# A four-layer network on one core: last depthwise result made on the upper partitions with Gelu by chunks, border memsets, an interleaved feed-forward tail, ten constant matmuls

## The chip, the core and the metric

The kernel runs on one core of a Trainium2 chip. The metric is device time in microseconds (us), median over runs. TensorE (PE) runs at one of two clock levels, 1.2 and 2.4 GHz; the profile gives the level that was granted as a share of the higher one (0.50 and 1.00).

## What is computed

The input is two images of 64 channels by 48 x 48 pixels. It goes through four layers, one after the other; both images lie side by side on the 128 partitions of one tile, `stream` (image 0 on partitions 0 to 63, image 1 on 64 to 127).

```python
x = _L0_conv_ref(x, ...)      # local attention, 7 x 7 windows
x = _L1_conv_ref(x, ...)      # below
x = _L2_conv_ref(x, ...)      # below
x = _L3_conv_ref(x, ...)      # mamba: projections, selective scan, group norm

def _L1_conv_ref(x, ...):
    res = x
    for _ in range(3):
        res = _unit(res, ...) # prelu(conv1x1) three times, softmax(q k) v over 2304 pixels,
                              # then gelu(conv3x3(att) + bc)
    return x + res

def _L2_conv_ref(x, ...):
    x = x + attention_over_channels(layernorm(x))
    return x + ffn(layernorm(x))
def _ffn(xn):                 # 64 -> 256 channels, depthwise 3x3, gelu, 256 -> 64
```

## The kernel before, in words

The program is five functions in a row (local_attention, full_attention, channel_attention, feed_forward, mamba). Each has one or more blocks, and at the end of a block all engines wait for one another. Inside a block every engine has its own list of instructions, in the order in which it is written, and waits on semaphores. The 2304 pixels are cut into NCH = 6 chunks of CH = 384 pixels, which is 8 rows of 48.

**full_attention** (L644 on) runs PASSES = 6 passes, three units for each of two images, image p % 2 in pass p. A pass has 54 steps; the lists of all engines follow one table of steps (ITERS), and `side_plan` says at which step a pass's extra work, the jobs, is done. A job `("conv", p, c)` is chunk c of the 3 x 3 convolution that ends pass p. PE makes it by nine matmuls (L859) whose output has two halves: partitions 0 to 63 and 64 to 127 of a PSUM bank hold the parts that must be added. ACT copies the upper half into `tmp` (L974), DVE adds the lower half to it and writes `y[0:64]` (L1105). After the sixth chunk ACT applies Gelu to `y[0:64]` in one instruction of 2304 elements (L995), and SP's queue sends a DMA that copies `y[0:64]` to `y[64:128]` (L1146), because the next pass wants both copies. For the last pass, image 1, DVE waits for that DMA and adds `y[64:128]` to `stream[64:128]` (L1135). The convolution of the last pass stands in the last steps, where no attention work is left: chunks 3, 4 and 5 come after the last attention chunk has been turned back (L963, L1092). `att`, the padded image (50 x 50) that the convolution reads, is zeroed whole by POOL at the start of the stage (L1216).

**channel_attention** begins with a LayerNorm (class at L1237): PE makes means (L1265), DVE subtracts (L1278), ACT squares (L1298), PE makes variances (L1270), DVE turns them, takes reciprocals and scales, and ACT writes the result (L1305).

**feed_forward** (L1427 on) has its own LayerNorm of the same kind. Ahead of it DVE makes six 128 x 128 diagonal matrices (L1570), and POOL zeroes `hid`, three padded images of 50 x 50 (L1450). Then there are four tiles (two images by two halves of the 256 channels), 24 chunks in all. For each: PE expands 64 channels to 128 (L1481, weights of 64 rows), ACT copies the result into `hid` (L1529), PE makes three of the nine taps of the depthwise convolution by diagonal matrices (L1491, weights of 128 rows), ACT and POOL make three (L1538, L1459 to L1467), DVE the last three and the sum (L1589, L1594), ACT applies Gelu (L1548). `contract` brings 256 channels back to 64 (L1502, PE) and `add` puts that into `stream` (L1578, DVE). For image 0 they are woven into the third tile; for image 1 all six come behind the fourth tile. An output bank of `contract` is one of two, so `contract` of a chunk waits for `add` of the chunk two before.

**mamba** opens with PE projections of `stream` (L1661, weights of 64 rows), which ACT copies out (L1693).

Some places already have constant matmuls, 128 x 512, whose result nobody reads: L352, L610 and L760.

## Time and profile before

| what | us |
|---|---|
| median of 3 runs | 1767.3 |
| lowest and highest of them | 1764.55 and 1768.41 |
| the profiled execution, its own time | 1764.17 |
| its span, first to last instruction | 1762.4 |

Over the span PE is busy for 86%, DVE for 72%, ACT for 58% and POOL for 57%, and the mean granted clock is 0.908 of the higher level. The profile is one execution. A line of its timeline has the start in us from the span's start, the busy time, engine, line, operation, output and inputs with their shapes, how many instructions were merged (x), and in brackets how long the engine sat idle before it and who ended that. Lines merge instructions that follow one another closely, so the time of a merged line is that of all of them. One matmul of 32-bit numbers appears as two records.

### The profile page before, as it was taken

Reading aid. Unit: us, or ns where it says so; the run is one execution under the profiler, and the core shown is the slowest. Engines: PE = TensorE matmul, PEld = TensorE weight load, DVE = VectorE, ACT = ScalarE, POOL = GpSimd, SP = SyncE. Lnnn points to the kernel's source line nnn. Section 1 sums busy time; section 2 is a strip of 40 time slices with the busy share of each in tenths; the row PEclk is TensorE's granted clock in tenths of the full one; section 3 lists DMA queues with packets and bytes.
Section 4 is the critical chain, followed back from the end, with each engine's and each line's share of the span. In section 5 each row is a group of like instructions: output and inputs, shape, how many; then the busy total and the mean of one; then the engine's idle time right before and its main releaser. Section 6 shows DMA issues by size and latency. Waiting matters only on the chain. (4 is left out here: it accounts for less than half of the span.)

```text
span 1762.4 us, 22180 instructions
## 1 busy us (share of the span) xinstructions
PE 1521.5 (86%) x7236; PEld 1186.4 (67%) x7236; DVE 1272.6 (72%) x1922; ACT 1029.8 (58%) x1590; POOL 1004.5 (57%) x770
## 2 busy tenths in 40 slices
PE   6999999989999998999899989866997747777776
PEld 4886788978888898889788988743443224444542
DVE  5886778768767776777677768345574579989985
ACT  2335667667776776666667767521643655545554
POOL 5114688569748865875687567401692025655552
PEclk9999999989998998999899989978896659989898
DMA  2100000000000000000000000000000000000000
GB/s 58 30 0 1 1 1 1 1 14 1 1 15 1 1 1 14 1 1 1 14 1 1 1 14 1 1 14 0 1 0 1 1 0 1 0 1 1 0 1 27
DMA packets 7878, 9.85 MB, mean 6 GB/s; under 512 B 6224, under 2 KB 6496, under 8 KB 7264
## 3 DMA queue, kind: packets, MB, share of 16 engines
q1 hardware_dynamic: 7504, 7.01, 2.0%
q10 hardware_dynamic: 272, 1.55, 0.3%
q8 instruction: 54, 0.88, 0.2%
q14 instruction: 48, 0.39, 0.1%
HBM read 2.33 MB, written 1.18 MB: 2 GB/s over the span
## 5 line engine op out<-in xcount | busy, mean ns | idle before, releaser
L1163 POOL TENSOR_TENSOR hsum<-hsum,hi 128x768 f32<-128x768 f32 x252 | 463.1, 1838 | 113.1 <-ACT hi L948 80.9
L1074 DVE TENSOR_TENSOR lo<-PS,hi 128x768 fp32r<-128x768 f32 x324 | 308.4, 952 | 125.9 <-ACT hi L948 124.1
L1059 DVE TENSOR_REDUCE kmx<-PS 128x1 f32<-128x512 f32 (+1 forms) x540 | 331.7, 631 | 35.6 <-PE PS L778 31.9
L938 ACT ACTIVATE PS<-PS 128x768 f32<-128x768 f32 x324 | 258.6, 798 | 74.1 <-PE PS L805 74.1
L948 ACT CAST hi<-PS 128x768 fp32r<-128x768 f32 x324 | 259.1, 800 | 10.0
L804 PE MATMUL PS<-q_hl,k_hh 128*128 128x384 f32 x648 | 237.6, 367 | 27.6 <-DVE lo L1074 26.3
L1913 POOL TENSOR_TENSOR hc<-h,cs 128x768 f32<-128x768 f32 x96 | 175.3, 1826 | 130.4 <-DVE h L1874 127.8
L821 PE MATMUL PS<-hi,vw 128*128 128x384 f32 x648 | 226.3, 349 | 0.0
L822 PE MATMUL PS<-lo,vw 128*128 128x384 f32 x648 | 226.0, 349 | 0.0
L805 PE MATMUL PS<-q_hm,k_l 65*128 65x384 f32 x648 | 225.8, 348 | 0.0
L778 PE MATMUL PS<-k_hh,q_hl 128*128 128x512 f32 (+1 forms) x540 | 217.9, 404 | 3.1 <-DVE full L1113 2.3
L1874 DVE TENSOR_TENSOR_SCAN h<-PS,last,dbx 128x768 f32<-128x768 f32 x96 | 174.3, 1816 | 8.0 <-ACT PS L1839 6.7
L1807 PE MATMUL PS<-hc,ident 128*128 128x384 f32 x384 | 152.3, 523 | 12.5 <-DVE yt L1879 10.8
L804 PEld LDWEIGHTS PS<-q_hl,k_hh 128*128 128x128 f32 x648 | 128.5, 198 | 49.2 <-DVE lo L1074 40.0
L1839 ACT ACTIVATE PS<-dt,amat 128x768 f32<-128x768 f32 x96 | 87.0, 906 | 91.7 <-DVE h L1874 91.7
L822 PEld LDWEIGHTS PS<-lo,vw 128*128 128x128 f32 x648 | 127.5, 197 | 9.0
L1789 PE MATMUL PS<-bc,hot_r 128*128 128x384 f32 x192 | 63.6, 416 | 79.1 <-DVE dbx L1863 59.5
L805 PEld LDWEIGHTS PS<-q_hm,k_l 65*128 65x128 f32 x648 | 128.5, 198 | 3.5
L821 PEld LDWEIGHTS PS<-hi,vw 128*128 128x128 f32 x648 | 128.3, 198 | 0.2 <-DVE lo L1074 0.2
L1163 POOL TENSOR_TENSOR hsum<-hi 128x768 f32<-128x768 f32 x36 | 65.4, 1816 | 100.0 <-ACT hi L948 80.0
L778 PEld LDWEIGHTS PS<-k_hh,q_hl 128*128 128x128 f32 x540 | 106.3, 197 | 23.4 <-DVE full L1113 10.8
L1807 PEld LDWEIGHTS PS<-hc,ident 128*128 128x128 f32 x384 | 77.4, 206 | 44.9 <-issue 19.1
(326 smaller groups left out, 2778.2 us busy)
## 6 DMA issues: line engine op xcount, KB each, us to landing
y<-y SPq DMA_DIRECT2D x6, 576.0 KB, 4.4
stream<-in_x ACTq DMA_DIRECT2D x1, 1152.0 KB
out<-res SPq DMA_DIRECT2D x3, 384.0 KB, 2.3
q<-qk_h SPq DMA_DIRECT2D x8, 45.6 KB
q<-qk_l SPq DMA_DIRECT2D x8, 45.6 KB
nat_conv<-in_L_conv_wc SPq DMA_DIRECT2D x2, 144.0 KB
k<-qk_h ACTq DMA_DIRECT2D x4, 45.6 KB
k<-qk_l ACTq DMA_DIRECT2D x4, 45.6 KB
```

Of the source, the lines that this page charges most:

```text
L778: pe.matmul(PS[:, bank(("key", g, j)), 0:at.stop - at.start], q_hl[b][:, q], k_hh[b][:, at], start=True, stop=True).then_inc(S["kmm"], 1)
L804: pe.matmul(o, k_hh[b][:, t], q_hl[b][:, chunk(c)], start=True, stop=False)
L805: mm = pe.matmul(o, k_l1[b][:, t], q_hm[:, g % 2, :], start=False, stop=True)
L821: pe.matmul(PS[:, BANK_O, 0:CH], vt[b][:, at:at + P], hi[:, n % NHI, h, :], start=first, stop=last)
L822: mm = pe.matmul(PS[:, BANK_O + 1, 0:CH], vt[b][:, at + C:at + C + P], lo[:, n % NLO, h, :], start=first, stop=last)
L938: act.activation(ps, ps, ACT.Exp).then_inc(S["pos"], 1)
L948: act.copy(hi[:, n % NHI, :, :], PS[:, BANK_S[n % 2]:BANK_S[n % 2] + 2, 0:CH]).then_inc(S["hi"], 1)
L1059: dve.tensor_reduce(kmx[:, g % 2, t, w:w + 1], PS[:, bank(("key", g, j)), 0:min(512, N - 512 * w)], AX.X, ALU.max).then_inc(S["kred"], 1)
L1074: dve.tensor_tensor(lo[:, n % NLO, :, :], PS[:, BANK_S[n % 2]:BANK_S[n % 2] + 2, 0:CH], hi[:, n % NHI, :, :].bitcast(F32), ALU.subtract).t ...
L1163: pool.tensor_tensor(hsum[:, g % 2], before, hi[:, n % NHI].bitcast(F32), ALU.add).then_inc(S["acc"], 1)
L1807: mm = pe.matmul(PS[:, BANK_Y + j, 0:CH], ident[:], hc[:, s % NB, j * CH:(j + 1) * CH], start=(s == 0), stop=(s == DS - 1))
L1913: pool.tensor_tensor(hc[:, s % NB, :], h[:, s % NB, :], cs[:, s % NB, :], ALU.mult).then_inc(s_hc, 1)
```

## The change

Five things are done.

- The last pass's convolution swaps its halves (`halves`): ACT copies the lower half of the bank into the upper partitions of `tmp`, and DVE adds on the upper partitions, so that the sum is written to `y[64:128]` directly. The DMA of the last pass is left out.
- The last pass's Gelu and the sum with `stream` go by chunks: chunks 0 to 2 together as soon as the last attention chunk has been summed, chunks 3, 4 and 5 each by itself (`last_gelu`, `last_add`), and the jobs of chunks 4 and 5 on ACT and DVE move behind the table of steps to stand between them.
- `att` and `hid` get zeros on their borders alone, by four memsets each, in place of one whole memset.
- The six contractions of image 1 begin inside the fourth feed-forward tile, three chunks behind its taps, and their sums four chunks behind (`contract(1, c - 3)`, `add(1, c - 4)`).
- Ten constant matmuls: six 128 x 512 behind the LayerNorm of the feed-forward (HOLD_LN), four behind its last contraction (HOLD_END).

```diff
+HOLD_LN, HOLD_END = 6, 4
+SOON = 3
...
-        tmp = sb("tmp1", [C, 2, CH])
+        tmp = sb("tmp1", [P, 2, CH])
...
+        LAST = [("conv", PASSES - 1, c) for c in range(SOON, NCH)]
+        def halves(p):
+            low, high = slice(0, C), slice(C, P)
+            return (high, low) if p == PASSES - 1 else (low, high)
...
-                        act.copy(tmp[:, n % 2, :], PS[C:P, bank(j), 0:CH]).then_inc(S["ctmp"], 1)
+                        own, other = halves(p)
+                        act.copy(tmp[own, n % 2, :], PS[other, bank(j), 0:CH]).then_inc(S["ctmp"], 1)
...
+                def last_gelu(a, b):
+                    at = slice(a * CH, b * CH)
+                    act.wait_ge(S["ycp"], NCH * (PASSES - 1) + b)
+                    act.activation(y[C:P, at], y[C:P, at], ACT.Gelu, bias=T["bc"][C:P]).then_inc(S["lgelu"], 1)
...
                     for j in JOBS.get(i, []):
-                        side(j)
+                        if j not in LAST[1:]:
+                            side(j)
                     if ended(i, 0) is not None:
                         sums(ended(i, 0))
+                    if ended(i, 0) == GROUPS - 1:
+                        last_gelu(0, SOON)
...
-                gelu(PASSES - 1)
+                for c in range(SOON, NCH):
+                    if c + 1 < NCH:
+                        side(("conv", PASSES - 1, c + 1))
+                    last_gelu(c, c + 1)
...
+                def last_add(a, b, n):
+                    at = slice(a * CH, b * CH)
+                    dve.wait_ge(S["lgelu"], n)
+                    dve.tensor_tensor(stream[C:P, at], stream[C:P, at], y[C:P, at], ALU.add)
...
-                last = slice((PASSES - 1) % B * C, ((PASSES - 1) % B + 1) * C)
-                dve.wait_ge(S["ydup"], 16 * PASSES)
-                dve.tensor_tensor(stream[last, :], stream[last, :], y[last, :], ALU.add)
+                last_add(0, SOON, 1)
+                for c in range(SOON, NCH):
+                    if c + 1 < NCH:
+                        side(("conv", PASSES - 1, c + 1))
+                    last_add(c, c + 1, c + 2 - SOON)
...
-                for p in range(PASSES):
+                for p in range(PASSES - 1):
                     sp.wait_ge(S["gelu"], p + 1)
                     sp.dma_start(y[C:P, :], y[0:C, :]).then_inc(S["ydup"], 16)
...
-                    pool.memset(att[b][:].bitcast(F32), 0.0)
+                    for edge in (0, A1 - 1):
+                        pool.memset(att[b][:, edge, :].bitcast(F32), 0.0)
+                        pool.memset(att[b][:, 1:A1 - 1, edge:edge + 1].bitcast(F32), 0.0)
...
-                pool.memset(hid[:], 0.0).then_inc(S["zero"], 1)
+                for edge in (0, A1 - 1):
+                    pool.memset(hid[:, :, edge, :], 0.0).then_inc(S["zero"], 1)
+                    pool.memset(hid[:, :, 1:A1 - 1, edge:edge + 1], 0.0).then_inc(S["zero"], 1)
...
                 ln.pe(pe)
+                for _ in range(HOLD_LN):
+                    pe.matmul(PS[:, 7, :], ident[:], stream[:, 0:512], start=True, stop=True)
...
                             contract(0, c)
-                for c in range(NCH):
+                        if i == 3 and c >= 3:
+                            contract(1, c - 3)
+                for c in range(NCH - 3, NCH):
                     contract(1, c)
+                for _ in range(HOLD_END):
+                    pe.matmul(PS[:, 7, :], ident[:], act_h[:, 0, 0:512], start=True, stop=True)
...
                             add(0, NCH - 1)
-                for c in range(NCH):
+                        if i == 3 and c >= 4:
+                            add(1, c - 4)
+                for c in range(NCH - 4, NCH):
                     add(1, c)
```

ScalarE at the end of full_attention, from the last sums to the barrier. `tmp` is the copied half, `osum` the attention sums, `attn` the padded image, `y` the result of the convolution. Before:

```order
L954 COPY osum<-PS 128x768
L963 CAST attn<-PS 64x8x48
L974 COPY tmp<-PS 64x384 x3
L995 ACT_TABLE_LOAD
L995 ACTIVATE y<-y,bc 64x2304
L756 UNCONDITIONAL_BRANCH
```

and with the change:

```order
L962 COPY osum<-PS 128x768
L1005 ACT_TABLE_LOAD
L1005 ACTIVATE y<-y,bc 64x1152
L971 CAST attn<-PS 64x8x48
L983 COPY tmp<-PS 64x384 x2
L1005 ACTIVATE y<-y,bc 64x384
L983 COPY tmp<-PS 64x384
L1005 ACTIVATE y<-y,bc 64x384 x2
L764 UNCONDITIONAL_BRANCH
```

The table load and the Gelu of chunks 0 to 2 have moved ahead of the cast of the last attention chunk, and the Gelus of the last three chunks stand between the copies of `tmp`, with one table load in all.

VectorE at the same place. `y<-PS,tmp` is the sum of the two halves, `stream<-stream,y` the sum with the input. Before:

```order
L1092 TENSOR_TENSOR attn<-PS,attn 64x8x48
L1105 TENSOR_TENSOR y<-PS,tmp 64x384 x3
L1135 TENSOR_TENSOR stream<-stream,y 64x2304
L756 UNCONDITIONAL_BRANCH
L1375 UNCONDITIONAL_BRANCH
```

and with the change:

```order
L1112 TENSOR_TENSOR attn<-PS,attn 64x8x48
L1126 TENSOR_TENSOR y<-PS,tmp 64x384
L1140 TENSOR_TENSOR stream<-stream,y 64x1152
L1126 TENSOR_TENSOR y<-PS,tmp 64x384
L1140 TENSOR_TENSOR stream<-stream,y 64x384
L1126 TENSOR_TENSOR y<-PS,tmp 64x384
L1140 TENSOR_TENSOR stream<-stream,y 64x384 x2
L764 UNCONDITIONAL_BRANCH
```

The sum with `stream`, one instruction at the end before, now follows the chunks; behind the last `y` stand the two last pieces of it.

TensorE at the end of feed_forward and the first matmuls of mamba. `hid,diag` are the three taps of a chunk, `act_h,wout` a contraction, `xnf,win` an expansion, `stream,win` mamba's first projections. Before:

```order
L1481 MATMUL PS<-xnf,win 128x384
L1491 MATMUL PS<-hid,diag 128x384 x3
L1502 MATMUL PS<-act_h,wout 64x384 x2
L1491 MATMUL PS<-hid,diag 128x384 x18
L1502 MATMUL PS<-act_h,wout 64x384 x12
L1447 UNCONDITIONAL_BRANCH
L1654 UNCONDITIONAL_BRANCH
L1661 MATMUL PS<-stream,win 128x384 x18
```

and with the change:

```order
L1526 MATMUL PS<-hid,diag 128x384 x12
L1537 MATMUL PS<-act_h,wout 64x384 x2
L1526 MATMUL PS<-hid,diag 128x384 x3
L1537 MATMUL PS<-act_h,wout 64x384 x2
L1526 MATMUL PS<-hid,diag 128x384 x3
L1537 MATMUL PS<-act_h,wout 64x384 x8
L1558 MATMUL PS<-act_h,ident 128x512 x4
L1478 UNCONDITIONAL_BRANCH
L1695 UNCONDITIONAL_BRANCH
L1702 MATMUL PS<-stream,win 128x384 x18
```

Two of the six contractions now stand between the taps of the last chunks, four behind them, and the four constant matmuls stand between the last contraction and the barrier.

## Rows read from the trace of the kernel before

**Rows 1.** Timeline of ACT, end of full_attention (start, busy us, instruction, [idle <- who ended it])

```profile
1134.55 0.47 ACT L963 CAST attn<-PS 64x384 fp32r<-64x384 f32 x1 [4.51 <-PE PS L845]
...
1141.14 1.28 ACT L995 ACT_TABLE_LOAD   x1
1142.44 2.21 ACT L995 ACTIVATE y<-y,bc 64x2304 f32<-64x2304 f32 x1
```

**Rows 2.** Timeline of DVE, end of full_attention

```profile
1141.16 0.55 DVE L1105 TENSOR_TENSOR y<-PS,tmp 64x384 f32<-64x384 f32 x1 [1.08 <-ACT tmp L974]
...
1149.13 2.56 DVE L1135 TENSOR_TENSOR stream<-stream,y 64x2304 f32<-64x2304 f32 x1 [7.42 <-DMA y<-y]
```

**Rows 3.** Timeline of PE, end of full_attention and first LayerNorm

```profile
1134.17 6.45 PE L859 MATMUL PS<-attn,conv_w 128*128 128x384 f32 x27
...
1152.66 6.83 PE L1265 MATMUL PS<-stream,ones 128*128 128x384 f32 x12 [12.05 <-PEq L122]
```

**Rows 4.** Timeline of ACT in mamba, an activation of 128 x 384 with a bias

```profile
1374.54 0.58 ACT L1708 ACTIVATE conv<-PS,bdt 128x384 f32<-128x384 f32 x1 [0.85 <-PE PS L1684]
```

**Rows 5.** Timeline of POOL, start of feed_forward

```profile
1211.72 6.35 POOL L1450 MEMSET hid<- 128x7500 f32 x1 [84.02 <-POOLq L122]
```

**Rows 6.** Timeline of DVE, end of channel_attention and start of feed_forward

```profile
1209.49 0.56 DVE L1409 TENSOR_TENSOR stream<-stream,PS 128x384 f32<-128x384 f32 x1 [0.22 <-PE PS L1372]
...
1211.76 7.23 DVE L1570 TENSOR_SCALAR diag<-ident,wdw 128x128 f32<-128x128 f32 x6 [0.93 <-PEq L122]
1218.92 0.54 DVE L1278 TENSOR_TENSOR xcf<-stream,PS 128x384 f32<-128x384 f32 x1
...
1224.04 0.55 DVE L1278 TENSOR_TENSOR xcf<-stream,PS 128x384 f32<-128x384 f32 x1 [0.28 <-PE PS L1265]
```

**Rows 7.** Line L1570 alone (ns min/median/max, then first and last start)

```profile
L1570 DVE TENSOR_SCALAR diag<-ident,wdw x6: 268/274/6382, 1211.8 to 1218.7; 128x128 f32<-128x128 f32 x6
```

**Rows 8.** Line L1216 alone, the other whole memset

```profile
L1216 POOL MEMSET attn<- x2: 2184/2186/2188, 169.4 to 171.5; 128x2500 f32 x2
```

**Rows 9.** Stretches: busy us of PE, PEld, DVE, ACT, POOL; granted clock; DMA

```profile
1211.70:1215.60 3.90, 1.53 (x4) 0.68 (x4) 3.84 (x2) 0.00 (x0) 3.88 (x1) 1.00 0.00 0
1234.30:1243.70 9.40, 8.86 (x14) 4.19 (x14) 1.54 (x4) 5.58 (x11) 0.00 (x0) 0.50 0.00 0
1302.00:1321.00 19.00, 19.00 (x57) 9.75 (x56) 14.96 (x28) 9.76 (x20) 17.29 (x17) 1.00 0.00 0
1330.10:1335.00 4.90, 4.83 (x8) 1.90 (x9) 0.96 (x2) 0.00 (x0) 0.00 (x0) 0.50 0.00 0
1341.90:1354.50 12.60, 12.60 (x24) 5.93 (x22) 7.26 (x5) 5.18 (x11) 2.02 (x1) 0.50 0.00 1
```

**Rows 10.** Timeline of PE, first expansions of the feed-forward

```profile
1234.39 2.90 PE L1481 MATMUL PS<-xnf,win 64*128 64x384 f32 x4 [5.79 <-ACT xnf L1305]
```

**Rows 11.** Timeline of ACT, a copy of the first feed-forward tile

```profile
1243.23 0.48 ACT L1529 COPY hid<-PS 128x384 f32<-128x384 f32 x1 [0.80 <-PE PS L1481]
```

**Rows 12.** Line L1459 alone, POOL's first instruction of each feed-forward chunk

```profile
L1459 POOL TENSOR_SCALAR part<-hid,wdw x24: 1239/1242/1254, 1243.8 to 1325.2; 128x384 f32<-128x384 f32 x24
```

**Rows 13.** Timeline of DVE, end of feed_forward

```profile
1328.87 0.57 DVE L1594 TENSOR_TENSOR PS<-PS,part 128x384 f32<-128x384 f32 x1 [1.10 <-POOL part L1467]
...
1338.00 0.56 DVE L1578 TENSOR_TENSOR stream<-stream,PS 64x384 f32<-64x384 f32 x1 [0.73 <-PE PS L1502]
```

**Rows 14.** Timeline of PE, end of feed_forward and start of mamba

```profile
1330.17 7.79 PE L1502 MATMUL PS<-act_h,wout 128*64 128x384 f32 x16 [5.93 <-DVE stream L1578]
1339.44 1.52 PE L1661 MATMUL PS<-stream,win 64*128 64x384 f32 x4 [1.47 <-PEq L122]
```

**Rows 15.** Line L760 alone, constant matmuls, two records each

```profile
L760 PE MATMUL PS<-stream,ident x16: 592/592/667, 140.5 to 147.0; 128*128 128x512 f32 x16
```

**Rows 16.** Timeline of PE, then of ACT, around a barrier behind constant matmuls

```profile
136.54 2.99 PE L610 MATMUL PS<-stream,ident 128*128 128x512 f32 x6
...
140.47 0.93 ACT L998 CAST x_hl<-stream 64x384 fp32r<-64x384 f32 x2 [3.56 <-PEq L122]
```

More of the change, by code:

```diff
@@ L682, in full_attention @@
                   "fold", "inv", "att_q", "xt", "att_hi", "att_lo",
-                  "jmm", "jneg", "jfull", "jhi", "jlo", "cmm", "ctmp", "ycp", "gelu", "ydup", "xlo", "res"):
+                  "jmm", "jneg", "jfull", "jhi", "jlo", "cmm", "ctmp", "ycp", "gelu", "lgelu", "ydup", "xlo", "res"):
             S[n] = sem("l1_" + n)
@@ L1104, in side @@
                                 dve.wait_ge(S["res"], 1)
-                        dve.tensor_tensor(y[0:C, chunk(c)], PS[0:C, bank(j), 0:CH], tmp[:, n % 2, :], ALU.add
+                        own, _ = halves(p)
+                        dve.tensor_tensor(y[own, chunk(c)], PS[own, bank(j), 0:CH], tmp[own, n % 2, :], ALU.add
                                           ).then_inc(S["ycp"], 1)
@@ L1122, in _ @@
                     for j in JOBS.get(i - 1, []):
-                        side(j)
+                        if j not in LAST[1:]:
+                            side(j)
                     if ended(i, 2) is not None:
@@ L1523, in _ @@
                 ln.act(act)
-                act.wait_ge(S["zero"], 1)
+                act.wait_ge(S["zero"], 4)
                 def copy(i, c):
```

## The prediction, written before the change was run

> **What bounds the kernel now.** I read the granted clock and the busy shares of the whole span first, then the timeline at the four places that the change touches, then the clock by stretches. The steps of full attention, the loop of the feed-forward and the scan are not touched, so what counts is the seams between stages, where one engine works and the others wait.
>
> At the end of full attention the last convolution takes TensorE until about 1140.6 [rows 3]. Then everything is a chain: the last sum of halves ends at 1141.71 [rows 2], ScalarE loads a table and makes one Gelu [rows 1], a DMA copies the result, and VectorE, idle for 7.42, adds it until 1149.13 + 2.56 = 1151.69 [rows 2]. TensorE has stood idle for 12.05 when the LayerNorm begins [rows 3].
>
> At the start of the feed-forward the reader is to see one long instruction among short ones: of six diagonals five take about 0.27 and one 6.38 [rows 7]. It began with POOL's memset of 6.35 and ended with it, at 1218.1 [rows 5, 6]: VectorE could not run it beside the memset. The LayerNorm, whose first subtraction stands behind, starts at 1218.92 [rows 6]. Later the loop is paced by POOL: 24 chunks start from 1243.8 to 1325.2, so (1325.2 - 1243.8) / 23 = 3.54 each [rows 12], with TensorE at full clock [rows 9]. Behind the last chunk, which ends at 1329.44 [rows 13], four contractions remain, at half clock until 1335 [rows 9, 14], and mamba's first matmul comes at 1339.44 [rows 14].
>
> **The change part by part.** The profiled execution took 1764.17; the median of the runs is 1767.3, so it is 3.1 below that.
>
> *Tail of full attention.* The Gelu of chunks 0 to 2 costs between half of 2.21 and all of it, plus a table load of 1.28: 2.4 to 3.5. It lies in ScalarE's idle 4.51 ahead of the last cast [rows 1]; if that cover were gone, this would come behind the last chunk. Their sum, half of 2.56, lies with one sum of halves (0.55) and chunk 3's sum between the ends of chunks 3 and 5, two pitches of 0.55 + 1.08 = 1.63 [rows 2]: 1.28 + 0.55 + 0.56 = 2.4 of 2.7. On the path, behind the last sum of halves at 1141.71, stand one Gelu of 384 and one sum of 384. The Gelu is bounded below by 0.47, the cast of the same shape [rows 1], above by 0.58, which has a bias as it has [rows 4], and I take that; the sum is 0.56 [rows 13]. With waits that makes 1142.9 in place of 1151.69: **-8.8**, ends -9.3 and -8.3. The DMA left out was the last on SP's queue; nothing stood behind it. The LayerNorm now starts after about 3.3 of TensorE idle; its means took 6.83 at low pace [rows 3], and 6 x (0.56 + 0.22) = 4.7 is the pace of full clock [rows 6]. I count **0**, ends 0 and -2.1, since an idle stretch of 5.93 also left the clock at half [rows 9, 14].
>
> *Borders of the attention images.* POOL loses two memsets of 2.19 [rows 8] and gains eight short ones. Behind them stand only the convolution's weights, first used after a whole pass: **0**, no end, as the pass covers it.
>
> *Borders of the hidden image.* From 7500 elements in 6.35 and 2500 in 2.19 [rows 5, 8], one element costs 0.83 ns and an instruction 0.11, so a border of 150 or 144 costs 0.23 and four 0.94. The six diagonals then end between 0.27 + 0.85 and 0.94 + 0.27 + 0.85 after 1211.76, where 0.85 is 7.23 - 6.38, the other five [rows 6, 7]. TensorE has the first means by then (1.53 for two chunks [rows 9]). So the first subtraction moves from 1218.92 to between 1213.0 and 1213.9: **-5.4**, ends -5.9 and -5.0. What is late next is the pace of the six subtractions: now 1218.92 to 1224.59, 5.67 [rows 6]; without the long idle the clock, full until 1215.6 [rows 9], should stay, and the pace is 5 x 0.78 + 0.56 = 4.46 [rows 6]: **-1.2**, ends -1.6 and 0.
>
> *Six constant matmuls.* Sixteen records start over 6.5 [rows 15], 0.43 each, so one matmul is 0.87 and six 5.2. They fit into the idle 5.79 ahead of the first expansion [rows 10]; at half clock they take 10.4 and hold it up by 4.6. What can they give? Chunks 2 to 5 of the first tile now come every 0.48 + 0.80 = 1.28 [rows 11] at half clock [rows 9]; at full clock 0.64 each, 2.6 in all, and POOL's loop starts that much earlier. But TensorE's projections in mamba, also with weights of 64 rows, kept it busy 12.60 of 12.60 at 0.50 [rows 9], having begun at full clock. So I expect the clock to fall again soon after the constants end: **-0.3**, ends -3 and 0. The Trainium skill (TensorE: Matmul & The Clock Gate, Part 1, What's actually happening) has "the default state is throttled, and activity releases the throttle"; by that rule back-to-back expansions would stay at 2.4 GHz and this term would be -2.6. The row on mamba speaks against it.
>
> *Feed-forward tail.* Three contractions are left behind the last chunk where there were four; the third, which waits for a sum behind the fifth chunk, lies in POOL's 3.54. They can start at about 1330.0 instead of 1330.17. Twelve records at 0.61 (4.83 / 8 [rows 9]) end at 1337.4, at full clock (0.33) at 1334. The clock came up 4.9 after the contractions began; one now comes some 3.5 earlier, so I take a rise at 1333.2 and an end at 1335.5, against 1330.17 + 7.79 = 1337.96 [rows 14]: -2.5, ends -4 and -0.5. Taps queued behind a woven contraction wait for a Gelu, but TensorE runs ahead of POOL there. Then four constants: 4 x 0.87 = 3.45, half a microsecond of it beside the last sum. That a barrier waits for such matmuls is shown where they stand already: they end at 139.53, and ScalarE, idle for 3.56, goes on at 140.47 [rows 16]. So the end is 1338.95, and mamba's first matmul 0.9 later, at 1339.85 against 1339.44: +0.4. Its projections may have full clock a little longer: -0.4, ends -1.3 and 0. Together **0**, ends -2.5 and +3.5 (constants at half clock).
>
> **Sum.** -8.8 - 5.4 - 1.2 - 0.3 + 0 = -15.7. From 1764.17 that is 1748.5, from the median 1751.6; I give **1750.0**, between them.
>
> **The rivals.**
>
> 1. *The clock is held.* Expansions and mamba's projections stay at full clock. In mamba 12.60 at half clock [rows 9] hold nine or ten chunks of 1.28; at 0.78 each that is some 5.0 less, and the expansions give 2.3 more: 1742.7. For it: constants end just ahead of both. Against it: the busy 12.60 at 0.50.
> 2. *The constants cost.* The clock is at half when they run: +4.6 ahead of the expansions, +3.5 at the end, the subtractions' 1.2 and 2.0 of the contractions lost: 1761.3. Against it: the matmuls ahead of the six end at full clock.
> 3. *The borders don't free VectorE.* If strided zeros cost as much as whole ones, or VectorE waits as long, 5.4 and 1.2 are lost: 1756.6. Against it: POOL's cost goes by elements in two rows.
> 4. *Slower: the loop loses its clock.* At half clock a feed-forward chunk asks TensorE for eight records of 0.64, two of expansion and six of taps, 5.1 against POOL's 3.54, so each such chunk costs 1.6. Thirteen of the 24 (20.8) would eat the 17.3 that 1750.0 stands below the median and the bound of no change; with all it would be some 1788. It would take an earlier, differently phased start that never lifts the clock. Against it: TensorE is busy 19.00 of 19.00 in that loop at 1.00 [rows 9].
>
> **How the numbers follow.** My forecast 0.71, rival 1 0.12, rival 2 0.08, rival 3 0.05, rival 4 0.04. A measurement of this kernel can tell about 0.2%, 3.5. Forecast, rivals 1 and 3 and three quarters of rival 2 are faster by more: 0.94; a quarter of rival 2, if its costs add up a little further, is within: 0.02; rival 4 is slower: 0.04. The range takes in the ends of the terms (some -22 and -9 from either base), rival 3, and part of rivals 1 and 2: 1741 to 1757.
>
> **What would show it.** In the profile after: the last sum with the input ends some 2.3 behind the end of the last convolution, with one table load and no DMA; six diagonals of 0.27 and a first subtraction about 2 after the stage's start; expansions of the first tile still mostly at 0.50; three contractions and four constants behind the last chunk, and mamba about 10.4 after that chunk's end, as before (1339.44 - 1329.44 = 10.0). It is wrong if a diagonal still takes microseconds, if the expansions run at 1.00, if a table load stands between the chunks' Gelus, or if POOL's 3.54 changes.

## The result and the profile after

The median fell from 1765.92 us (four runs, 1759.59 to 1768.41) to 1738.33 us (four runs, 1729.85 to 1741.62). The four before are the three known ahead of the prediction and one more. The ratio is 0.9851 with a 95% interval of 0.9814 to 0.9889: 20 to 33 us faster. The prediction, 1750.0 with a range of 1741 to 1757, is too slow, and the median lies below its range. The profiled execution after took 1736.72, its span 1735.0, against 1762.4 before.

Cut at instructions that both traces have, the 27.4 us between the two spans come from these stretches (starts and ends from the timelines; the stretch "to the last copy of its first half" ends when ScalarE has copied out the twelfth of mamba's first projections):

| stretch | before | after | difference | predicted |
|---|---|---|---|---|
| start to the last copy of attention sums | 1130.04 | 1126.31 | -3.73 | 0 |
| to the LayerNorm's first matmul | 22.62 | 13.89 | -8.73 | -8.8 |
| to the first diagonal of the feed-forward | 59.10 | 57.97 | -1.13 | 0 |
| to the first subtraction | 7.16 | 1.52 | -5.64 | -5.4 |
| to the first expansion | 15.47 | 14.11 | -1.36 | -1.2 |
| to POOL's first step | 9.42 | 8.28 | -1.14 | -0.3 |
| to the end of the last depthwise chunk | 85.63 | 84.84 | -0.79 | in the line above |
| to mamba's first matmul | 10.00 | 9.27 | -0.73 | +0.4, with -2.5 among its terms |
| to the last copy of its first half | 14.67 | 9.89 | -4.78 | -0.4 |
| to the end | 408.29 | 408.92 | +0.63 | 0 |

Two places went as worked out. At the end of full attention, ScalarE's timeline shows one table load ahead of the cast, and one short Gelu behind each of the last sums; it answers to [rows 1]:

```profile
1126.32 1.28 ACT L1005 ACT_TABLE_LOAD   x1
1127.62 1.25 ACT L1005 ACTIVATE y<-y,bc 64x1152 f32<-64x1152 f32 x1
1130.73 0.47 ACT L971 CAST attn<-PS 64x384 fp32r<-64x384 f32 x1 [1.86 <-PE PS L853]
...
1137.29 1.33 ACT L1005 ACTIVATE y<-y,bc 64x384 f32<-64x384 f32 x2
```

The reader is to see that the chain of [rows 1, 2] behind the last convolution (load, Gelu of 2304, DMA, sum of 2304) has shrunk to a Gelu and a sum of 384. On VectorE (first two rows) that sum starts at 1138.65 and ends the stage. At the start of the feed-forward (last two rows) the six diagonals take 1.59 together, where one of them alone took 6.38 [rows 7]:

```profile
1137.41 0.56 DVE L1126 TENSOR_TENSOR y<-PS,tmp 64x384 f32<-64x384 f32 x1 [0.53 <-ACT tmp L983]
...
1138.65 0.56 DVE L1140 TENSOR_TENSOR stream<-stream,y 64x384 f32<-64x384 f32 x1 [0.17 <-ACT y L1005]
...
1198.17 1.59 DVE L1609 TENSOR_SCALAR diag<-ident,wdw 128x128 f32<-128x128 f32 x6 [0.91 <-PEq L124]
1199.69 0.54 DVE L1309 TENSOR_TENSOR xcf<-stream,PS 128x384 f32<-128x384 f32 x1
```

POOL's memsets beside them cost 0.22 to 0.51, against 6.35 in [rows 5]:

```profile
1198.13 0.22 POOL L1482 MEMSET hid<- 128x150 f32 x1 [74.12 <-POOLq L124]
...
1198.72 0.51 POOL L1483 MEMSET hid<- 128x144 f32 x1
```

The place that went otherwise is TensorE's. From its timeline, the LayerNorm after 3.33 of idle, the six constants and the expansions, then the contractions, the four constants and mamba's projections, and ScalarE's last copy of them:

```profile
1140.20 6.07 PE L1296 MATMUL PS<-stream,ones 128*128 128x384 f32 x12 [3.33 <-PEq L124]
...
1207.84 5.31 PE L1506 MATMUL PS<-stream,ident 128*128 128x512 f32 x12
...
1213.80 1.52 PE L1516 MATMUL PS<-xnf,win 64*128 64x384 f32 x4 [0.66 <-ACT xnf L1336]
...
1217.16 5.59 PE L1516 MATMUL PS<-xnf,win 64*128 64x384 f32 x10 [1.83 <-ACT hid L1568]
...
1307.65 4.06 PE L1537 MATMUL PS<-act_h,wout 128*64 128x384 f32 x12 [2.03 <-DVE stream L1617]
1311.64 3.70 PE L1558 MATMUL PS<-act_h,ident 128*128 128x512 f32 x8
1316.19 1.52 PE L1702 MATMUL PS<-stream,win 64*128 64x384 f32 x4 [0.85 <-PEq L124]
1318.09 8.12 PE L1702 MATMUL PS<-stream,win 64*128 64x384 f32 x24 [0.37 <-ACT xh L1734]
...
1325.60 0.48 ACT L1734 COPY xh<-PS 128x384 f32<-128x384 f32 x1 [0.17 <-PE PS L1702]
```

The four constants hold the barrier up: the last sum ends at 1311.75 + 0.56 = 1312.31, mamba comes 3.88 later. But the projections then run one record every 8.12 / 24 = 0.34, which is full clock. Busy times by stretch say the same (TensorE's busy time is the second figure, the granted clock the third from the end):

```profile
1218.00:1222.00 4.00, 3.98 (x9) 1.72 (x7) 0.00 (x0) 1.92 (x4) 0.00 (x0) 0.60 0.01 2
...
1307.60:1316.00 8.40, 7.69 (x20) 3.00 (x20) 2.05 (x4) 0.00 (x0) 0.00 (x0) 1.00 0.00 0
1316.00:1326.00 10.00, 9.44 (x28) 4.08 (x28) 8.34 (x5) 6.97 (x14) 4.18 (x5) 1.00 0.00 1
1330.00:1340.00 10.00, 9.56 (x15) 4.11 (x16) 2.96 (x6) 3.65 (x8) 0.00 (x0) 0.58 0.00 0
```

Before, the same projections were busy 12.60 of 12.60 at 0.50 [rows 9]. That row starts 2.5 us behind mamba's first matmul; the stretch just ahead of it, from that matmul on, had full clock before the change too:

```profile
1339.44:1341.90 2.46, 2.09 (x6) 1.07 (x7) 1.44 (x2) 2.21 (x4) 2.12 (x5) 1.00 0.00 0
```

So the change did not bring mamba to full clock; it kept it there. The expansions, as forecast, lose the clock: two at full pace, then 0.60 from 1218.

The first line of the table, -3.73, lies where nothing was changed. It arises in local attention, between 36 and 56 us. Before:

```profile
36.00:46.00 10.00, 8.60 (x40) 8.06 (x39) 5.86 (x18) 2.80 (x8) 1.20 (x5) 0.60 0.52 69
46.00:56.00 10.00, 10.00 (x63) 9.60 (x63) 6.88 (x25) 2.83 (x8) 1.36 (x6) 0.72 0.19 30
```

and after:

```profile
36.00:46.00 10.00, 8.50 (x56) 7.77 (x56) 7.41 (x25) 3.84 (x11) 1.49 (x6) 0.83 0.50 68
46.00:56.00 10.00, 9.66 (x77) 8.50 (x75) 8.56 (x30) 3.21 (x10) 1.44 (x6) 1.00 0.18 29
```

The same work, and in both the clock falls near 38 us, but it is full again near 41 after and near 52 before.

### The profile page after: what moved, and what is told of

The parts are those of the page before. It is cut to its first block and busy times, and to the rows that moved or that the text cites. A ratio compares the mean times of both kernels' runs of the same rounds, so it can differ in the third digit from the quotient of the medians.

```text
span 1735.0 us, 22234 instructions
## 1 busy us (share of the span) xinstructions
PE 1514.0 (87%) x7256; PEld 1179.0 (68%) x7256; DVE 1266.4 (73%) x1925; ACT 1030.3 (59%) x1593; POOL 995.4 (57%) x779
```

## The experiments

All are edits of the changed kernel. The theory after seeing the result (A in most): three of the clock terms were too small, mamba's above all, since projections with weights of 64 rows can keep full clock. Its rival is the prediction's own sum: constants and weaving are worth 0.3. Since the time up to the last copy of attention sums differs from execution to execution (1119.0 to 1138.9 in the sixteen profiles taken), the stages are read from one profile each, and the times carry their interval. By their times alone only 4, 5 and 6 stand mostly apart from the changed kernel (0.9852 in experiment 1); for the others a verdict rests on the stages of one execution.

**1. The same kernel again.** No edit.

> The changed kernel once more, unaltered. Theory A (the 3.9 us gained in local attention between 36 and 51 us are the clock's own variation from execution to execution, as the change does not touch that stage): the granted clock comes back at another moment than 41 us in this execution, so the stretch may cost up to 3.9 more; time 1730 to 1742. Theory B (the shorter instruction stream shifts something there for good): the clock is back near 41 us again and the offset of 3.9 stays. In mamba both expect the twelve first projections at full clock again (last copy some 10 us behind mamba's first matmul).

1733.74 us, ratio 0.9852 (0.9821 to 0.9884). The local stretch was the one of before, to the hundredth in the clock:

```profile
36.00:46.00 10.00, 8.60 (x40) 8.08 (x40) 5.88 (x19) 2.80 (x8) 1.22 (x5) 0.60 0.51 69
46.00:56.00 10.00, 10.00 (x64) 9.61 (x63) 6.89 (x24) 2.83 (x8) 1.34 (x6) 0.72 0.20 30
```

So those 3.73 are no effect of the change: theory A. In the next kernel the stretch stood at 1.00 throughout. Mamba's first half again took 9.89.

**2. Without the four constants.**

```diff
-HOLD_LN, HOLD_END = 6, 4
+HOLD_LN, HOLD_END = 6, 0
```

> The changed kernel without the four constant matmuls behind the feed-forward. Theory A (those four carry the clock into mamba): the barrier comes when the last sum is done, some 3.0 us earlier (constants end at 1315.34, the last sum at 1312.31), but the first projections fall to half clock, and the last copy of the first half comes 14.7 us behind mamba's first matmul in place of 9.9, +4.8: in all +1.8, about 1740. Theory B (the contractions, twelve records at full clock, carry it already): the 3.0 are saved and the 9.9 stays: about 1735.

1736.56 us, ratio 0.9873 (0.9836 to 0.9911). By stage it is theory A: 0.87 from the last sum to mamba's first matmul in place of 3.88, and 14.15 in place of 9.89 for the first half, +1.25 in all. Three stretches of its trace: contractions, mamba's first 2 us, the projections after:

```profile
1303.10:1310.20 7.10, 5.75 (x12) 2.03 (x12) 2.69 (x5) 0.48 (x1) 0.00 (x0) 0.76 0.00 0
1311.00:1313.00 2.00, 1.62 (x5) 0.75 (x5) 0.97 (x2) 1.99 (x4) 1.67 (x5) 1.00 0.00 0
1314.00:1325.00 11.00, 11.00 (x22) 5.47 (x20) 6.38 (x4) 4.49 (x10) 1.49 (x1) 0.51 0.00 1
```

Mamba begins at full clock, loses it 3 us later and is at half for the 11 us of the last row, although TensorE is then busy throughout.

**3. Without the six constants.**

```diff
-HOLD_LN, HOLD_END = 6, 4
+HOLD_LN, HOLD_END = 0, 4
```

> The changed kernel without the six constant matmuls ahead of the expansions. Theory A (they keep the clock for the first expansions only): from the first expansion to POOL's first step 9.4 us as before the change in place of 8.3, +1.1: about 1739.5. Theory B (the LayerNorm's own matmuls, now without the long idle, keep the clock as well): 8.3 stays, 0: 1738. Theory C: the clock comes back later in the loop too, at 1.28 a chunk more, up to +5.

1738.13 us, ratio 0.9876 (0.9843 to 0.9909). Theory A and a little of C: 9.43 from the first expansion to POOL's first step (8.28 with them), and the loop 85.32 in place of 84.84. The six are worth 1.15 + 0.48 = 1.6, not 0.3; mamba's 9.88 does not need them.

**4. The contractions behind the loop again**, four constants kept.

```diff
-                        if i == 3 and c >= 3:
-                            contract(1, c - 3)
-                for c in range(NCH - 3, NCH):
+                for c in range(NCH):
                     contract(1, c)
...
-                        if i == 3 and c >= 4:
-                            add(1, c - 4)
-                for c in range(NCH - 4, NCH):
+                for c in range(NCH):
                     add(1, c)
```

> The changed kernel with the six contractions of the second image behind the loop again, the four constants still behind them. Theory A (woven contractions keep TensorE warm, so that the last ones run at full clock): without them the contractions start at half clock; from the last chunk's end to mamba's first matmul 12 to 13 us (10.0 before the change and 2 to 3 of constants) in place of 9.3: +3, about 1741. Theory B (the clock is full there anyway): the whole row of contractions is 24 records at 0.32 in place of 12, less the idle that they have, +1 to +1.5: about 1739.5. Mamba's first projections at full clock in both.

1745.99 us, ratio 0.9910 (0.9879 to 0.9941). From the last chunk to mamba 12.36 in place of 9.27 to 10.96, as theory A has it. But neither theory had the rest: with the four constants in place, mamba began at full clock and lost it some 2 us later, and the first half took 14.92.

```profile
1321.90:1323.90 2.00, 1.63 (x5) 0.75 (x6) 0.98 (x2) 1.99 (x4) 1.66 (x5) 1.00 0.00 0
1325.00:1336.00 11.00, 11.00 (x22) 5.70 (x21) 6.26 (x4) 4.32 (x9) 1.37 (x1) 0.50 0.00 1
```

So constants ahead of the barrier are not enough by themselves.

**5. Only the tail of full attention and the borders.** The edits of 4, and both counts of constants 0.

> Only the tail of full attention and the borders stay in; the six contractions are behind the loop again and there are no constant matmuls of the change. Theory A (the rest of the change acts by TensorE's clock and is worth several us): first expansion to POOL's first step 9.4 us (8.1 to 8.3 in the changed kernel), the loop 0.4 longer, last chunk to mamba's first matmul 10.0 (9.3 to 11.0), mamba's first half projected 14.2 to 14.9 behind its first matmul (9.9): some 6 us above the changed kernel, about 1740 to 1744. Theory B (the prediction's sum: constants and weaving are worth 0.3): within 1 of the changed kernel, 1734 to 1739. Both: 13.9 from the last copy of the attention's sums to the LayerNorm and 1.5 from the diagonals to the first subtraction.

1744.32 us, ratio 0.9901 (0.9867 to 0.9936): theory A. The stages are those foretold: 13.90 and 1.52 as in the changed kernel; 9.44, a loop of 85.41, 10.03 and 14.62 as before the change. The ratio makes 17 us of 1761.02, near the -8.8, -5.4 and -1.2 that the prediction gave to these parts; what it put at -0.3 and 0 is the rest.

**6. Both sets of images set to zero whole.**

```diff
-                for edge in (0, A1 - 1):
-                    pool.memset(hid[:, :, edge, :], 0.0).then_inc(S["zero"], 1)
-                    pool.memset(hid[:, :, 1:A1 - 1, edge:edge + 1], 0.0).then_inc(S["zero"], 1)
+                pool.memset(hid[:], 0.0).then_inc(S["zero"], 1)
```

and the same for `att`.

> The changed kernel with both sets of images set to zero whole again (attention images and hidden image). Theory A (VectorE's diagonals and the memset of the hidden image can't run side by side; the attention's images cost nothing): first diagonal to first subtraction 7.1 in place of 1.5, the six subtractions 1.4 slower or equal, 5.6 to 7.0 in all, 1740 to 1745; the start of full attention unchanged. Theory B (the diagonals waited for something else): 1.5 stays and the time too. Theory C: POOL's two memsets of 2.19 hold up the first convolution as well: up to 4 more at the start of full attention.

1745.38 us, ratio 0.9910 (0.9882 to 0.9939): theory A. VectorE's diagonals, POOL's memset beside them:

```profile
1199.43 7.22 DVE L1605 TENSOR_SCALAR diag<-ident,wdw 128x128 f32<-128x128 f32 x6 [0.91 <-PEq L124]
...
1199.39 6.35 POOL L1479 MEMSET hid<- 128x7500 f32 x1 [74.05 <-POOLq L124]
```

7.16 to the first subtraction as before the change, and 16.83 from there to the first expansion in place of 14.11, as TensorE idled 6.23 behind the second mean and ran the next 10.2 us at a mean clock of 0.70. That second cost, 2.72, is larger than theory A had it (1.4 or equal). The last copy of attention sums, at 1127.65, stands within the spread of the others, so `att` costs nothing that can be seen. The Trainium skill states (SBUF — State Buffer, Who interferes with whom) that a VectorE `tensor_scalar` in a mode with two ports and a GpSimd instruction shut each other out for a whole instruction. That agrees with these rows, 7.22 beside one memset of 6.35 and 1.59 beside four short ones; in which mode the diagonals ran, no row shows.

**7. Two constants ahead of the last three contractions, none behind them.**

```diff
-HOLD_LN, HOLD_END = 6, 4
+HOLD_LN, HOLD_END = 6, 0
...
+                for _ in range(2):
+                    pe.matmul(PS[:, 0, :], ident[:], act_h[:, 0, 0:512], start=True, stop=True)
                 for c in range(NCH - 3, NCH):
                     contract(1, c)
```

> The changed kernel with two constant matmuls ahead of the last three contractions, in TensorE's idle 2.0 us there, and none behind them. Theory A (busy time ahead of the contractions holds the clock through them and into mamba): last chunk to the last sum 5.4 (5.4 to 7.1 in the changed kernel), then 0.9 to mamba's first matmul in place of 3.9, and its first projections stay at full clock, 9.9: 3 to 4.5 us below the changed kernel, about 1731 to 1734. Theory B (only busy time right ahead of the barrier counts): contractions at full clock, but the projections fall to half, 14.2 to 14.9: +1.3 to +2 or, with the contractions' 0 to 1.7, about the same time.

1735.60 us, ratio 0.9875 (0.9839 to 0.9912): theory B. The contractions ran at full clock (5.39 to the last sum), the barrier at 0.88, and the projections took 15.22.

**8. Two constants behind the first two expansions.**

```diff
                     expand(0, c)
+                    if c == 1:
+                        for _ in range(2):
+                            pe.matmul(PS[:, 7, :], ident[:], stream[:, 0:512], start=True, stop=True)
```

> The changed kernel with two more constant matmuls behind the first two expansions, in TensorE's idle 1.8 us there. Theory A (the clock falls at 1219 because TensorE stood idle for 1.8 us while ScalarE finished the LayerNorm's outputs): expansions 3 to 6 now come every 0.64 in place of 1.28, and POOL's loop starts 6 us behind the first expansion in place of 8.1 to 8.3: 2.2 less, about 1732 to 1736. Theory B (expansions with weights of 64 rows don't hold the clock): they fall to 1.28 as before, 0, or +0.5 if the constants hold up the third expansion.

1737.18 us, ratio 0.9867 (0.9831 to 0.9903). In the trace the mechanism is theory A's, at half its size: ten records in 3.93 at full clock, where the changed kernel needed 5.59.

```profile
1213.48 1.98 PE L1546 MATMUL PS<-stream,ident 128*128 128x512 f32 x4
1215.39 3.93 PE L1516 MATMUL PS<-xnf,win 64*128 64x384 f32 x10
```

POOL's first step came 7.08 behind the first expansion, 1.2 earlier and not 2.2, as the changed kernel had part of these ten records at full clock already. The same two constants gave 7.09 in 11 and 12 too, so with the 1.83 of idle filled the expansions kept the clock in three profiles of three: it is the idle that loses it, not their weights of 64 rows.

**9. Two constants ahead of the barrier in place of four.** `HOLD_END = 2`.

> The changed kernel with two constant matmuls behind the feed-forward in place of four. Theory A (any busy time right ahead of the barrier carries the clock over it): from the last sum to mamba's first matmul 2.1 us in place of 3.9, the first half still projected in 9.9: 1.7 less, about 1734. Theory B (it takes the length of four): the clock falls some 2 us behind mamba's first matmul, 14.2 to 15.2 in place of 9.9: +2.5 to +3.5, about 1739 to 1740.

1740.47 us, ratio 0.9873 (0.9834 to 0.9911). By stage theory A: 2.17 and 9.88, the clock full in the profiled execution. The median does not bear it out: A gave about 1734, and 1740 is what theory B gave. As 12 shows the same code with the clock lost, the six executions may have been of both kinds; that is not on record.

```profile
1323.70:1325.70 2.00, 1.58 (x5) 0.73 (x5) 0.93 (x2) 1.98 (x4) 1.65 (x5) 1.00 0.00 0
1326.50:1333.50 7.00, 7.00 (x23) 2.82 (x21) 6.61 (x4) 4.67 (x10) 1.73 (x1) 1.00 0.01 1
```

**10. None ahead of the barrier, two behind mamba's first two projections.**

```diff
                         project(n, 0, "xh_mm", "xh", 0)
+                        if n == 1:
+                            for _ in range(2):
+                                pe.matmul(PS[:, 6, :], ident[:], stream[:, 0:512], start=True, stop=True)
```

with `HOLD_END = 0`.

> The changed kernel without constants behind the feed-forward, but with two behind mamba's first two projections, where TensorE waits 0.4 us for ScalarE. Theory A (the clock falls in mamba because of the idle stretches on both sides of its first two projections, and filling the second is enough): 0.9 from the last sum to mamba's first matmul in place of 3.9, the first half projected in 10.3 to 11.3 in place of 9.9: 1.6 to 2.6 less, about 1733. Theory B (the idle stretch at the barrier alone lets it fall): 15 to 16 in place of 9.9, +2 to +3, about 1739.

1732.83 us, ratio 0.9837 (0.9804 to 0.9870). Theory A: 0.87 and 11.36, the clock full; the two constants are on the path there and make the half 1.5 longer than 9.88. Without them (2) it was 0.87 and 14.15.

```profile
1322.60:1324.60 2.00, 2.00 (x6) 0.94 (x7) 0.98 (x2) 1.99 (x4) 1.66 (x5) 1.00 0.00 0
1325.50:1333.50 8.00, 8.00 (x25) 3.40 (x24) 6.19 (x4) 4.37 (x10) 1.57 (x1) 1.00 0.00 1
```

**11. The edit of 8, and four constants ahead of mamba's second projections of the first image.**

```diff
+                        if b == 0:
+                            for _ in range(4):
+                                pe.matmul(PS[:, 7, :], ident[:], stream[:, 0:512], start=True, stop=True)
                         for n in image:
                             project(n, 1, "z_mm", "sz", 2)
```

> The changed kernel with two constant matmuls behind the first two expansions (the kernel of that experiment again) and four ahead of mamba's second projections of the first image, in TensorE's idle 3.7 us there. Theory A (the clock falls wherever TensorE waits for some microseconds, and busy time in the wait keeps it): 1.1 from the expansions as measured alone, and the four projections of the second half that are left come every 0.64 in place of 1.28, -2.6, with up to 2 more from what follows at full clock: 3.7 to 5.7 less, about 1730 to 1734. Theory B (projections with weights of 64 rows lose the clock also behind constants): -1.1 alone, about 1736.

1733.98 us, ratio 0.9837 (0.9801 to 0.9874). Theory A: 7.09 at the expansions, the second projections at full clock, and from the last copy of mamba's first half to the last instruction on `dtx` 71.89 in place of 74.92 to 75.40 in the kernels of 1 to 10, 3.3 less than the 75.17 of the changed kernel's profile.

```profile
1331.41 3.70 PE L1714 MATMUL PS<-stream,ident 128*128 128x512 f32 x8
1335.04 4.53 PE L1705 MATMUL PS<-stream,win 64*128 64x384 f32 x12
```

Stage by stage this version is 1.2 + 3.3 = 4.5 below the changed kernel. The two intervals of the ratio overlap almost wholly, so the timing does not tell the two apart.

**12. All in one:** 8, 9 and 11, and six constants behind the second image's first two projections.

```diff
                             project(n, 1, "z_mm", "sz", 2)
+                            if n == NCH + 1:
+                                for _ in range(6):
+                                    pe.matmul(PS[:, 7, :], ident[:], stream[:, 0:512], start=True, stop=True)
```

> The changed kernel with two constant matmuls behind the first two expansions, two in place of four ahead of the barrier, four ahead of mamba's second projections of the first image and six behind the first two of the second image (TensorE idle 9.0 us there). Theory A (the gains by stage add up): 1.1 from the expansions, 1.7 at the barrier, 3.2 from the first image's second projections as measured, and 2.5 to 3.5 from the second image's: 8.5 to 9.5 below the changed kernel, about 1727 on a chip where that takes 1736. Theory B (in the second image the six start at half clock and last 10.4, longer than the idle 9.0): 6.0 less 1.4 or more at most: 1730 to 1732.

1738.93 us, ratio 0.9853 (0.9822 to 0.9884): neither. The gains do not add up, because two of them did not come whole. With the same two constants ahead of the barrier as in 9, the first half took 14.15 here. And from its last copy to the last instruction on `dtx` it was 73.56 where 11 had 71.89, although this version has six constants more in that stretch: the four constants ahead of the second projections began at half clock and took 5.23 in place of 3.70.

```profile
1320.90:1322.90 2.00, 1.59 (x5) 0.74 (x5) 0.94 (x2) 1.99 (x4) 1.66 (x5) 1.00 0.00 0
1324.50:1335.00 10.50, 10.50 (x18) 4.88 (x18) 5.80 (x4) 4.24 (x9) 0.93 (x1) 0.50 0.00 1
```

**13 and 14. The unwoven contractions with two constants, and with four once more.**

> The six contractions behind the loop again and two constants behind them in place of four. Theory A (without woven contractions the clock falls in mamba, whatever constants follow): first half projected in 14.2 to 15.2, as with four (14.9). Theory B (it falls or stays by where the idle stretches lie after the clock's last rise; with four constants mamba's first matmul came 8 us behind it, where it stayed some 7): it stays, 9.9.

> The kernel with the six contractions behind the loop and four constants once more, unaltered. Theory A and B of the run beside it both expect 14.9 again from mamba's first matmul to the last copy. Theory C (chance from execution to execution, as in local attention): 9.9 this time, or another value between.

One profile and one time each, 1743.67 and 1746.93. With two constants the clock stayed (9.88), which is theory B of 13; with four it fell again (15.15), as A and B of that run had it. The stretches of 13:

```profile
1324.30:1326.30 2.00, 1.59 (x5) 0.73 (x5) 0.94 (x2) 1.98 (x4) 1.66 (x5) 1.00 0.00 0
1327.00:1334.00 7.00, 7.00 (x23) 2.91 (x21) 6.67 (x4) 4.58 (x10) 1.83 (x1) 1.00 0.00 1
```

So neither weaving nor the number of constants decides it alone. In all sixteen profiles mamba's first matmul comes at full clock; in the seven with a slow first half the clock fell 1.4 to 3.2 us behind it.

The place in one table; "half" is the time from mamba's first matmul to the last copy of its first half:

| contractions, constants ahead of the barrier | last sum to mamba | half | profiles |
|---|---|---|---|
| woven, 4 | 3.88 to 3.89 | 9.88 to 9.89 | 6 of 6 (after, 1, 3, 6, 8, 11) |
| woven, 2 | 2.17 | 9.88, 14.15 | 9, 12 |
| woven, 0 | 0.87, 0.88 | 14.15, 15.22 | 2, 7 |
| woven, 0, two inside mamba | 0.87 | 11.36 | 10 |
| unwoven, 4 | 3.88, 3.89 | 14.92, 15.15 | 4, 14 |
| unwoven, 2 | 2.17 | 9.88 | 13 |
| unwoven, 0 | 0.88 | 14.67, 14.62 | before, 5 |

With no constant between the contractions and the barrier or inside mamba the clock was lost in four profiles of four, with two or four between them in three of eleven.

## Why the prediction was wrong

**Right:** the tail of full attention (-8.73 for -8.8, and 13.9 in each of the experiments); the free diagonals (-5.64 for -5.4, and back to 7.16 with whole memsets); the pace of the six subtractions (-1.36 for -1.2); the attention's borders (nothing seen); the six constants hidden in TensorE's idle time; the loop at POOL's pace. The expansions came back to half clock as forecast, but by luck: the prediction's reason was their weights of 64 rows, and experiment 8 shows the idle 1.83 in its place.

**The failed step** is "Its projections may have full clock a little longer: -0.4, ends -1.3 and 0". It measured -4.78 in the profile after, and -4.3 between experiments 2 and 1. The reading under it was wrong: from "busy 12.60 of 12.60 at 0.50" [rows 9] the text concluded that projections with weights of 64 rows lose the clock. That row starts where the clock had just fallen, and shows only that they do not win it back within it. At half clock they stay there (11.00 of 11.00 at 0.50 in experiment 4); once past the first 3 us at full clock, they stay there through the first half too (7.00 of 7.00 at 1.00 in experiments 9 and 13). So it is decided around mamba's first two projections. Two idle stretches lie there, at the barrier (0.85 with constants ahead of it, 1.47 without) and behind the two (0.37). In experiment 10, with constants in the second alone, the clock stayed; that is one profile, and as 9 and 12 differ with the same code there, it does not show the idle stretches to be the cause. The price of the four constants was met: 3.0 on the path.

This was the mechanism of rival 1, given 0.12, with "some 5.0 less" for mamba. The rule that the prediction cites for the expansions, from the Trainium skill (TensorE: Matmul & The Clock Gate, Part 1, What's actually happening), says that activity releases the throttle. Mamba's full clock after the constants agrees with it; the 11.00 us of unbroken activity at 0.50 in experiment 4 do not. The expansions, for which that rival gave 2.3 more, were not back to back: the idle 1.83 let the clock fall, and with it filled (8) they kept it.

**Terms that were mis-sized**, in the profile after all to one side: the six constants, -0.3, measured -1.6 (experiment 3), within their ends; the LayerNorm's means and what follows, 0, measured -1.13 (-0.8 to -1.2 in the kernels 1 to 14), within theirs. From the last chunk to mamba the +0.4 was -0.73 in the profile after and +0.96 in that of experiment 1: there the last contractions start at half clock, so its end moves with the clock from execution to execution. These and mamba's 4.4 make up the 8.6 by which the touched stretches, -24.3, exceed the sum of -15.7.

**Not of the change:** the -3.73 of local attention in the profile. The six runs of experiment 1, whose profile lacks it, give the same ratio, 0.9852; where the clock stood in the executions without a profile is not on record. Part of the distance between 1738.33 and 1750.0 may thus be luck.

**Open:** why two constants kept the clock in 9 and 13 and not in 12, and four not in 4 and 14. Those kernels differ in where the idle stretches lie after the clock's last rise. Where that rise came in the ten us ahead of mamba's first matmul, it lay 5.05 to 6.80 us ahead in the profiles that kept the clock with constants ahead of the barrier (1, 6, 8, 9, 11, 13), and 3.80, 8.00 and 8.23 in those that lost it (12, 4, 14). But no experiment set that place by itself, so the runs do not settle that it is the reason. The six of six with four woven constants may be luck in part; the gain of 4.8 is not assured for another program around it.

## What to carry to other kernels

A busy stretch at half clock says what that work does not win back, not what made the clock fall: before pricing it, look at the row just ahead of the fall and at the idle stretches in it, and if no row shows the same work keeping full clock, keep both cases in the range with real weight. Look for the short idle stretches around a barrier or behind a first pair of buffers, and price a constant matmul there by what the next ten microseconds cost at each level; put it in an idle stretch off the path (experiments 8 and 11) rather than ahead of the barrier, where four cost 3.0. And where a time differs by several us in stages that nobody touched, read a change by its own stretches in several profiles.

## What the runs showed of the hardware

Not expected: the same projections ran 7 to 8 us at full clock (9, 10, 13) and 11 to 13 us at half (before, 2, 4), busy throughout in both. In 11 matmuls with weights of four rows (`wdt`, from 1346.06 on) ran at full clock too, for some 4.6 us before it fell at 1350.7. The row takes in matmuls with weights of 128 rows ahead of them:

```profile
1344.00:1350.00 6.00, 4.92 (x12) 1.84 (x12) 3.27 (x6) 4.05 (x9) 0.00 (x0) 1.00 0.00 1
```

And in local attention the same instructions had half clock not at all (2, 8), for some 3 us (after) or some 13.5 (before, 1), according to the execution; between before and after that made the 3.73 us. Busy throughout did not end it: before, TensorE was busy for the whole of these 13.5 us at 0.50.

```profile
38.10:51.60 13.50, 13.50 (x62) 13.22 (x61) 7.72 (x23) 2.91 (x9) 1.07 (x4) 0.50 0.41 55
```
